# Border weights transferred as two halves around the shared expert's, and the second bias product as one matmul of stacked parts

## The diff under test

The last pair of the first layer is transferred as two halves: its down part goes in pair 15's old place, the shared expert's weights and the second gate follow, and its up part, needed by unit 16, comes after them with a semaphore of its own. The second biases are sent from the host as three copies at rows 0, 32 and 64 (72 KB with zeros between, in place of 8 KB). On the chip ScalarE rounds all of it to fp32r and VectorE overwrites rows 32 to 39 with the rest. The routing weights are stacked as upper, upper and lower part, transposed together, and one fp32r matmul of 72 rows gives upper times upper, upper times lower and lower times upper.

```diff
             sp.dma_start(up_of(0).rearrange("p k f -> p (k f)"), w_first).then_inc(first_up_in, 16)
-            for v in range(FIRST1):
+            for v in range(FIRST1 - 1):
                 load_pair(v)
+
+            last = FIRST1 - 1
+            sp.wait_ge(up_done, ups_through(last - PAIR_SLOTS + 1))
+            sp.wait_ge(w_lo, last - PAIR_SLOTS + 1)
+            sp.dma_start(down_of(last), w_pairs[last, :, UP:UP + DOWN]).then_inc(pair_in[last % PAIR_SLOTS], 16)
             sp.dma_start(sh_down_sb[:], w_sh_down).then_inc(sh_down_in, 16)
             sp.dma_start(sh_up_sb[:].rearrange("p k f -> p (k f)"), w_sh_up).then_inc(sh_up_in, 16)
             sp.dma_start(packed[:, GATE1:PACK], pack[:, GATE1:PACK]).then_inc(gate1_in, 16)
+            sp.dma_start(up_of(FIRST1).rearrange("p k f -> p (k f)"), w_pairs[last, :, 0:UP]).then_inc(up_first1_in, 16)
...
+                elif v == FIRST1:
+                    pe.wait_ge(up_first1_in, 16)
...
-                    nc.tensor.transpose(ps_m[0:E0, 0:S], comb0[:], ident[:]).then_inc(comb_turned, 1)
+                    nc.tensor.transpose(ps_m[0:B2_ROWS, 0:S], comb0_parts[:], ident[:]).then_inc(comb_turned, 1)
                 if v == B2_STEP:
-                    pe.wait_ge(b2_in, 16)
+                    pe.wait_ge(b2_lo, 1)
                     pe.wait_ge(comb0_t_ready, 1)
-                    nc.tensor.matmul(ps_a[:, 0:D], comb0_t[:], b2_sb[:], start=True, stop=True).then_inc(b2_done, 1)
+                    nc.tensor.matmul(ps_a[:, 0:D], comb0_t[:], b2_parts[:], start=True, stop=True).then_inc(b2_done, 1)
...
-                    nc.scalar.activation(comb0_t[:], ps_m[0:E0, 0:S], ACT.Copy).then_inc(comb0_t_ready, 1)
+                    nc.scalar.activation(comb0_t[:], ps_m[0:B2_ROWS, 0:S], ACT.Copy).then_inc(comb0_t_ready, 1)
                 for u in split_in(v):
                     upper_weights(u)
+                if v == B2_STEP - 4:
+                    act.wait_ge(b2_in, 16)
+                    nc.scalar.activation(b2_parts[:], b2_sb[:], ACT.Copy).then_inc(b2_hi, 1)
...
-                nc.vector.tensor_scalar(comb0[:], chosen[:, 0:E0], row_inv[:], None, ALU.mult
-                                        ).then_inc(comb_ready, 1)
+                link(nc.vector.tensor_scalar(comb0[:], chosen[:, 0:E0], row_inv[:], None, ALU.mult))
+
+                upper = comb0_parts[:, 0:2 * B2_GAP].rearrange("p (t e) -> p t e", t=2)[:, :, 0:E0]
+                link(nc.vector.tensor_copy(upper.bitcast(F32R), comb0[:].unsqueeze(1).broadcast_to([P, 2, E0])))
+                nc.vector.tensor_tensor(comb0_parts[:, 2 * B2_GAP:B2_ROWS].bitcast(F32R), comb0[:],
+                                        comb0_parts[:, 0:E0], ALU.subtract).then_inc(comb_ready, 1)
...
+            nc.vector.memset(comb0_parts[:], 0.0)
...
+                if v == B2_STEP - 3:
+                    dve.wait_ge(b2_hi, 1)
+                    low = slice(B2_GAP, B2_GAP + E0)
+                    nc.vector.tensor_tensor(b2_parts[low, :], b2_sb[low, :], b2_parts[low, :].bitcast(F32),
+                                            ALU.subtract).then_inc(b2_lo, 1)
```

More of the change, by code:

```diff
@@ L52 @@
 ROUTE_STEP, TURN_STEP, B2_STEP = 1, 4, 6
+B2_GAP = 32
+B2_ROWS = 2 * B2_GAP + E0
 CATCH_UP, CATCH_UP1 = 7, FIRST1 + 6
@@ L107, in flamingo_kernel @@
         gains = packed[:, GAINS:GATE0]
-        b2_sb = sb("b2_sb", [E0, D])
+        b2_sb = sb("b2_sb", [B2_ROWS, D])
+        b2_parts = sb("b2_parts", [B2_ROWS, D], F32R)
         x_rows = sb("x_rows", [P, D])
@@ L156, in flamingo_kernel @@
         comb0 = sb("comb0", [P, E0])
-        comb0_t = sb("comb0_t", [E0, S])
+        comb0_parts = sb("comb0_parts", [P, B2_ROWS])
+        comb0_t = sb("comb0_t", [B2_ROWS, S], F32R)
         comb1 = sb("comb1", [P, E1, REP])
@@ L181, in flamingo_kernel @@
             sem(n) for n in ("first_in", "second_in", "gate1_in", "b2_in", "sh_up_in", "sh_down_in", "stored"))
-        first_up_in = sem("first_up_in")
+        first_up_in, up_first1_in = sem("first_up_in"), sem("up_first1_in")
         pair_in = [sem(f"pair_in{s}") for s in range(PAIR_SLOTS)]
@@ L200, in flamingo_kernel @@
             sem(n) for n in ("comb_ready", "comb_turned", "comb0_t_ready", "comb1_t_ready", "b2_done"))
+        b2_hi, b2_lo = sem("b2_hi"), sem("b2_lo")
         w_hi, w_lo, sh_hi, sh_lo = (sem(n) for n in ("w_hi", "w_lo", "sh_hi", "sh_lo"))
@@ L837 @@
     gains = np.concatenate([a["g_xattn"], a["g_ffn"]])
-    shared = {"b2": a["L0_ffn_b2"], "w_first": w_up[0], "w_last": w_down[-1],
+    b2 = np.zeros((B2_ROWS, D), np.float32)
+    for part in range(3):
+        b2[part * B2_GAP:part * B2_GAP + E0] = a["L0_ffn_b2"]
+    shared = {"b2": b2, "w_first": w_up[0], "w_last": w_down[-1],
               "w_pairs": np.concatenate([w_up[1:], w_down[:-1]], axis=2), "w_sh_up": w_sh_up, "w_sh_down": w_sh_down}
```

## The computation

```python
x = x + jnp.tanh(g_xattn[0]) * _L0_xattn_ref(_layernorm(x), ctx_2048, mask_BxS2_bk0)
x = x + jnp.tanh(g_ffn[0]) * _L0_ffn_ref(_layernorm(x), ...)       # 8 experts of 1024, top 2
x = x + jnp.tanh(g_xattn[1]) * _L1_xattn_ref(_layernorm(x), ctx_2048, ctx_2048)
x = x + jnp.tanh(g_ffn[1]) * _L1_ffn_ref(_layernorm(x), ...)       # 64 experts of 176, top 6, one shared of 352

# _L0_ffn_ref, after comb (tokens x 8) has the routing weights of the two best experts
h = jax.nn.gelu(jnp.einsum('nd,edf->enf', x, w1) + b1[:, None, :])
expert_out = jnp.einsum('enf,efd->end', h, w2) + b2[:, None, :]
out = jnp.einsum('ne,end->nd', comb, expert_out)
```

## Where the time went without the edit

| | |
|---|---|
| measured, median of 3 | 149.19 us (149.17 to 149.3) |
| the profiled execution | 149.9 us, its span on the slowest core 148.0 us |
| spans of the 8 cores | 147.4 to 148.0 us, granted clock 0.999 to 1.000 |
| PE busy | 142.1 us, 96% |
| DVE busy | 110.9 us, 75% |
| ACT busy | 92.0 us, 62% |
| chain that ended last | PE 67%, DMA 24%, DVE 4%, issue 2% |
| HBM read | 41.42 MB |

### Its profile

How to read it: one execution, slowest core, us unless ns; L and a number is a source line. 1 busy time by engine, 2 the same in 40 slices (tenths; PEclk the granted TensorE clock), 3 DMA queues, 4 the chain that set the end, 5 groups by cost and what they waited for, 6 DMA issues and landing times.

```text
span 148.0 us, 2907 instructions; the slowest of 8 cores (147.4 to 148.0 us)
## 1 busy us (share of the span) xinstructions
PE 142.1 (96%) x1099; PEld 135.2 (91%) x1099; DVE 110.9 (75%) x194; ACT 92.0 (62%) x172; POOL 4.9 (3%) x14
## 2 busy tenths in 40 slices
PE   7989999999999999969999999999999999999992
PEld 7969999989999999857999999999999999999991
DVE  0547999878778788683689987698777776777762
ACT  3157966555768555827669976767766557666330
POOL 2101400000000000000100000000000000000000
PEclk9999999999999999999999999999999999999999
DMA  5999999999999999999999999999999999700001
GB/s 126 224 303 339 317 319 352 339 326 299 352 326 326 339 337 303 353 332 339 310 352 341 319 359 328 345 310 343 339 345 330 330 352 324 261 6 0 0 4 35
DMA packets 6509, 41.74 MB, mean 282 GB/s; under 512 B 728, under 2 KB 1248, under 8 KB 1760
## 3 DMA queue, kind: packets, MB, share of 16 engines
q1 hardware_dynamic: 6336, 41.36, 85.1%
q10 hardware_dynamic: 160, 0.20, 0.4%
HBM read 41.42 MB, written 0.13 MB: 281 GB/s over the span
## 4 chain that ended last, share of the span: by engine, by line
PE 67%; DMA 24%; DVE 4%; issue 2%; ACT 1%; POOL 0%; DVEq 0%; POOLq 0%
PE ps_up L297 33%; DMA weights_sb<-in_w_pairs 24%; PE ps_o L336 14%; PE ps_o L338 7%; PE ps_up L265 3%; PE ps_up L311 2%; PE ps_o L325 2%; PE ps_o L326 1%; PE ps_o L327 1%; PE ps_m L359 1%; ACT split L472 1%; PE ps_up L441 1%; PE ps_a L373 1%; DVE stats L587 1%; PE ps_up L431 0%
## 5 line engine op out<-in xcount | busy, mean ns | idle before, releaser
L297 PE MATMUL ps_up<-xt,weights_sb 128*128 128x128 f32 x592 | 71.9, 275 | 0.0
L297 PEld LDWEIGHTS ps_up<-xt,weights_sb 128*128 128x128 f32 x592 | 69.0, 192 | 0.9
L593 DVE TENSOR_TENSOR split<-weights_sb,split 128x1024 fp32r<-128x1024 f32 x38 | 46.3, 1220 | 5.4 <-ACT split L472 5.4
L472 ACT ACTIVATE split<-weights_sb 128x1024 fp32r<-128x1024 f32 x38 | 40.1, 1059 | 9.0 <-DMA weights_sb<-in_w_pairs 9.0
L336 PE MATMUL ps_o<-split,hid_hi 128*128 128x512 f32 x84 | 31.8, 413 | 0.0
L603 DVE TENSOR_TENSOR hid_lo<-hid,hid_hi 128x512 fp32r<-128x512 f32 (+1 forms) x38 | 26.0, 684 | 1.6 <-ACT hid_hi L482 1.0
L505 ACT ACTIVATE act_sb<-ps_up 128x512 f32<-128x512 f32 x21 | 12.5, 597 | 17.6 <-PE ps_up L297 17.6
L338 PE MATMUL ps_o<-split,hid_lo 128*128 128x256 f32 x84 | 23.4, 279 | 0.0
L664 DVE TENSOR_TENSOR hid<-act_sb,comb_t 128x512 f32<-128x512 f32 x21 | 14.5, 691 | 10.7 <-ACT act_sb L505 10.7
L325 PE MATMUL ps_o<-split,hid_hi 128*128 128x256 f32 x68 | 20.4, 301 | 0.7 <-DVE hid_lo L603 0.7
L494 ACT ACTIVATE hid<-ps_up,packed 128x128 f32<-128x128 f32 x60 | 17.0, 369 | 6.5 <-PE ps_up L297 6.5
(11 more groups left out here) (146 smaller groups left out, 83.7 us busy)
## 6 DMA issues: line engine op xcount, KB each, us to landing
weights_sb<-in_w_pairs SPq DMA_DIRECT2D x37, 1024.0 KB, 27.6
sh_up_sb<-in_w_sh_up SPq DMA_DIRECT2D x1, 768.0 KB, 31.3
weights_sb<-in_w_first SPq DMA_DIRECT2D x1, 512.0 KB, 5.8
weights_sb<-in_w_last SPq DMA_DIRECT2D x1, 512.0 KB, 24.3
sh_down_sb<-in_w_sh_down SPq DMA_DIRECT2D x1, 384.0 KB, 31.7
packed<-in_pack ACTq DMA_DIRECT2D x1, 190.0 KB, 3.1
packed<-in_pack SPq DMA_DIRECT2D x1, 128.0 KB, 2.8
out_x<-x_rows SPq DMA_DIRECT2D x1, 128.0 KB, 1.8
```

Of the source, the lines that this page charges most:

```text
L297: m = nc.tensor.matmul(dst[:, c * S:(c + 1) * S], up_of(v)[:, k, c * P:(c + 1) * P], (xr_t if v == 0 else xt)[:, k, :], start=k == 0, stop ...
L472: nc.scalar.activation(split[:, v % SPLIT_SLOTS, 0, :], down_of(v), ACT.Copy).then_inc(w_hi, 1)
L593: nc.vector.tensor_tensor(split[:, slot, 1, :], down_of(v), split[:, slot, 0, :].bitcast(F32), ALU.subtract).then_inc(w_lo, 1)
```

## Expected

The prediction took the last weight transfer to bound the border and TensorE the chain after it. Border estimates of 1.4 and 1.0 us, bias product included, gave 1.2 us saved: 148.0 us, range 147.5 to 148.8.

## On the chip

Change in run time: -0.53%.

The changed kernel takes 148.34 us (median of 6, 148.31 to 148.62) against 149.2 us of the kernel before (median of 6, 149.03 to 149.34): a ratio of 0.9947, 95% interval 0.9936 to 0.9957, 0.86 us less.

The account below looks back on a forecast made before the run.

Parts of the forecast that it names:

- The saving of the product: First layer's bias multiplication: its 0.63 us step shrinks towards the 0.12 us of split matmuls, saving about 0.5 us on TensorE.
- The border wait: End of the first layer: halving the last pair brings its lower weights about 1.6 us sooner, gaining 1.0 to 1.4 us.
- The sum, 1.2 us: Total gain taken at the border, between 1.4 us from ScalarE's path and 1.0 us from VectorE's queue.
- The added small operations: ScalarE's and VectorE's extra work, 0.25 to 0.45 us each, goes into idle time before the transpose at step 4.
- The pair of the last step but one: Step before the border: its pair, already waited for until 55.73, comes 0.2 us later, not sooner.
- The feared slowdown by growing waits: Before the border: later pairs pushed back, ScalarE's waits grow, VectorE falls behind; about 149.7 us, slower by over 0.2% chance 0.06.
- The gain is kept in the second layer: After the border: all of the 1.2 us is kept, because the second layer's weights have a long lead.
- the 64 KB more in front: Larger bias transfer ahead of the pairs: 64 KB more, costing about 0.2 us.

## Afterwards

### Why the direction and size came out, and which step was wrong

The kernel got 0.86 us faster (149.2 to 148.34 us, ratio 0.9947, 0.9936 to 0.9957), inside the forecast of 147.5 to 148.8 and close to its 148.0. One of the two reasons given for it was wrong.

**Main cause: the shorter bias product on TensorE.** TensorE bounds the kernel (96% of the chain that ended last in ordinary executions, before and after), and the step that holds the product went from 4.03 us to 3.34 us, against 3.22 us for a step without it. The product costs 0.12 us in place of 0.81 us, 0.69 us less. From the start of layer 0's first up projection to the end, the mean of the 8 cores was 134.03 us in an ordinary execution of the kernel before and 133.34 us in the profiled one of the changed kernel, 0.69 us less again. With the stacked product alone the kernel took 148.9 us against 149.22 (ratio 0.998, 0.9961 to 1.0), and on a chip at a mean granted clock of 0.93, 157.32 us against 157.8 (0.9964, 0.9942 to 0.9986). With the last pair in two halves and the old product it took 149.12 against 149.22 us (1.0000, 0.9986 to 1.0013). The Trainium skill, "FP8 and Floating Point Precision", section "TensorE Precision Notes", says that true FP32 takes four passes through the array. The trace agrees in direction: the float32 product shows as two 8x256 matmuls over 0.69 us and delays the next matmul by 0.63 us, the reduced one of 72x256 by 0.20 us (29.92 to 30.12), and the plain stream has one at each 0.12 us.

**The saving of the product, forecast as 0.5 us, was under-sized.** It is 0.69 us. The forecast took the 0.63 us from the product to the matmul behind it, less the 0.12 us of a plain matmul. The new product takes 0.20 us there, so this part is 0.43 us. Two parts lie outside that interval: the float32 product also began 0.17 us later behind the up projection (1.88 against 1.71 us), and the matmuls behind it ran 0.09 us longer to the next up projection (1.52 against 1.43 us). Both show only when one measures from up projection to up projection. Why they arise was not tried.

**The border wait, forecast to bring the last lower weights 1.6 us sooner and, with the product, 1.0 to 1.4 us of time, was the wrong step.** Of the 1.2 us taken, 0.7 us beyond the product's 0.5 us hang on it. It was read from one execution of the kernel before that took 149.9 us, 0.7 us over its median. There ScalarE waited until 59.78 us for the last pair, and the stretch from the last up projection to the last addition was 7.23 us on the slowest core. In another execution, of 149.15 us, that wait was there too, 0.72 us long on the slowest core, but the GELU behind it still waited 0.30 us for TensorE, and the stretch was 6.3 us on all 8 cores, as short as after the change. So that ordinary execution had nothing at the border to give, and neither had the median one, as the 1.0000 of the halves alone shows. The failed step is to take the wait of one execution, longer than the median, as a property of the kernel.

**The halves protect the product's gain; by themselves they are worth nothing.** With the product alone TensorE comes to the border 0.69 us sooner, which is more than the slack of 0.28 to 0.59 us that seven of the 8 cores had in the ordinary execution of before (0.81 us on the last), and meets the pair's landing: the stretch was 6.77 to 6.95 us on three of 8 cores in one execution and 6.36 to 7.69 us on five of 8 in another. With both parts it was 6.29 or 6.30 us on all cores in both profiled executions. How much time this is worth is less sure. Side by side on one chip the whole change took 148.82 us (ratio 0.9979, 0.9951 to 1.0007) and the product alone 149.15 us (0.999, 0.9972 to 1.0008), which overlap; the mean of the cores' spans was 0.58 and 0.44 us below that of the kernel before. The mechanism is shown in the traces. Its price is estimated from these two pairs of numbers at 0.1 to 0.3 us, and is not shown clear of noise.

**The sum, 1.2 us, came near the measured 0.86 us because one term was too small and one too large.** The forecast's closeness is luck: 0.5 us for the product should have been 0.69 us, and 0.7 us for the border should have been nothing beyond keeping that. The mean of the cores' spans fell from 147.03 us (ordinary executions of before, on a chip of a later session) to 146.23 us, 0.80 us, and 0.69 us of that is the product. In the profiled executions the rest lies ahead of the first up projection, which began at 12.68 us after and at 12.87 us in the ordinary execution of before, in the mean of the cores. Whether the change has a part in that stays open.

**The added small operations cost nothing, as forecast.** ScalarE's rounding of the bias rows took 0.43 us and VectorE's three operations 0.41, 0.18 and 0.17 us, and the steps that hold them, 3.21 and 3.22 us, and the one with the transpose, 3.34 us, are as long as before within 0.01 us. The pair of the last step but one, expected 0.2 us later, was split at 54.38 us, against 55.73 us in the long execution of before and 54.65 us, without a wait, in the ordinary one. The feared slowdown by growing waits did not come in this execution.

**The gain is kept in the second layer, as forecast.** From the last addition of layer 0 to the end of the span it is 82.9 us before and 82.8 us after.

**The forecast that the 64 KB more in front cost 0.2 us stays open.** At a mean clock of 0.93 the kernel before with 72 KB instead of 8 KB took 157.9 us against 157.8 (1.0003, 0.9982 to 1.0025), but there TensorE is slower and hardly waits for any transfer. It was not run at a clock of 1.0. The traces at that clock show layer 0 beginning no later with the 72 KB (12.68 to 12.79 us against 12.87 to 13.01 us, means of the cores).

**The gain is not the same in each session.** In a later one the same change gave 0.9979 (0.9951 to 1.0007): the mean of the core spans still fell by 0.58 us (147.00 to 146.42), but the slowest core's median only by 0.25 us (147.3 to 147.05), and the slowest core is what counts. In the trace of such an execution, core 3 was at 147.2 us and the others at 146.0 to 146.6. A late pair in the middle of layer 0 held up the split of its weights and the expert sum that frees the output bank, and one step took 3.62 us in place of 3.22. Core 3 and four others had also lost 0.3 to 0.5 us in one of the first steps of layer 0. A faster TensorE uses up the slack before the transfers in every step, so one slow transfer on one of 8 cores can take back a part of the gain; that this is why the sessions differ is argued from one trace and not shown.

### What to carry to other kernels

A profile is one execution: set its time beside the median first, and where it is longer, look whether the wait on its chain is what makes it longer. Of a wait at an engine that feeds another, ask what the fed engine would have waited for anyway; only the part beyond that slack is on the path. Price a short float32 product inside a stream of reduced ones by the distance of the same instruction in two neighbouring steps (4.03 against 3.22 us), not by its own bar (0.69 us), and expect that a gain on TensorE brings its later steps nearer to the transfers.

### What the runs showed of the hardware

The first session's clock was unexpected. In the run with the stacked product alone on that chip, where the whole kernel took 157.32 us, the table of stretches of core 0 shows (columns: stretch, length, PE busy, PEld busy, DVE busy, ACT busy, POOL busy, granted clock, share of the DMA engines, GB/s):

```profile
26.00:33.00 7.00, 7.00 (x55) 7.00 (x54) 4.46 (x6) 3.74 (x11) 0.00 (x0) 0.81 1.01 349
...
55.00:60.00 5.00, 5.00 (x46) 5.00 (x44) 4.01 (x7) 2.62 (x6) 0.00 (x0) 0.97 0.97 305
...
100.00:130.00 30.00, 30.00 (x227) 28.29 (x227) 23.94 (x30) 20.96 (x31) 0.00 (x0) 1.00 0.96 323
```

The granted clock was 0.81 of 2.4 GHz in the mean of one stretch, between the two levels of 1.2 and 2.4 GHz, and 1.00 later, though TensorE had been busy all the time in each of these stretches. What made the chip do so was not tried. Where it was low, a step of layer 0 took 3.73 us instead of 3.22, while the transfers moved 336 GB/s from 15 to 50 us, against 330 GB/s in the profiled execution of before at the full clock. So the same kernel is bound by TensorE with room before the transfers at one clock, and close to its transfers at the other.

The transfers of the profiled execution before moved 330 GB/s from 15 to 50 us. The Trainium skill, "HBM Reference", section "Specifications (TRN2)", gives about 358 GB/s as the effective share of one core. No slice of the pages before and after is far above it (359 and 365 GB/s at most), so the trace agrees.
